# Transformer block with a routed feed-forward: a new ramp, one half tile fewer, nine shared chunks ahead of the tiles and seven behind, and the last sums shared by two engines

## The chip, the cores and the metric

One core of a Trainium2 chip. The metric is the device time of one launch in microseconds, the median of the runs. Engines are named as in the profile: PE (TensorE, PEld its weight loads), DVE (VectorE), ACT (ScalarE), POOL (GpSimd), SP (SyncE, which here only issues DMAs).

## The reference

```python
# x: 32 x 256 x 128; 16 heads of depth 8; 8 experts, d_ff 512, T = 8192 tokens
x = x + attention(layernorm(x))              # wq, wk, wv, softmax, wo, bias bo
x = x + ffn(layernorm(x))

def ffn(x):                                  # flat = x.reshape(T, D)
    probs = softmax(flat @ router_w.T)
    topk_p, topk_i = top_k(probs, 2)
    topk_w = topk_p / max(topk_p.sum(-1), 1e-9)
    combine = zeros(T, E).at[arange(T), topk_i].add(topk_w)
    out = 0
    for e in range(E):
        out = out + mlp(flat, w_fc[e], w_proj[e]) * combine[:, e:e + 1]
    return out + mlp(flat, shared_fc, shared_proj)

def mlp(x, w_fc, w_proj):
    return square(relu(x @ w_fc.T)) @ w_proj.T
```

## The kernel before, in words

The order of all work is written out by hand, engine by engine, as steps `t` with slots `h` of 0 to 15; engines meet by semaphores only.

**Attention** takes one batch of 256 rows a step. Step `t` computes the scores of batch `t` (PE, L791), their row maxima (DVE `row_max`, L1265), the transposed scores and exponentials of batch `t - 2`, and prepares batch `t + 2`: `normalise_in` (POOL, L672 to L680: centre, scale, and add the bias bo to x), transpose (L755), projections to q and k (L765, L769), and a split of q and k into three bf16 parts: `q_hi` (ACT, L1038), `qk_left` (DVE, L1260, the remainder), `qk_mid` (ACT, L1091), `qk_lo` (POOL, L687). The parts are stored to DRAM (L540, L474) and loaded back stacked (L481 for batch 0, L522 for others). The steps from `FIRST = -3` to -1 are the **ramp**: no scores yet. x comes in twelve groups (`X_GROUPS`, load_group L469): batches 0 and 1 alone, then 2 to 5, 6 to 9, 10 to 17, and seven pairs later on. `first_stats` (L1223, L1229) makes their means and variances on DVE where `RAMP_STATS` says. `route_constants` (L1373 on) casts the tables for routing at step 0 on DVE, ahead of the first row maximum.

**Routing** runs on DVE as a chain of 30 small links for each of eight groups of four batches (`link`); PE's `count` (L880 to L885) stands in the chain behind link 16, POOL's `scatter` (L654) writes the normalised rows into slots by expert behind link 28.

**Feed-forward** takes work in units `b` of 512 rows: `PRE` shared chunks, then the tiles of the experts, then the remaining `POST` shared chunks. Per unit: `turn_rows` (tiles alone, PE L937), `high`/`low` (ACT L1112, DVE L1442: the input split in two parts), `up` (PE L960), `rectify` (DVE L1474), `square` (ACT L1124), `down` (PE L976), `finish` (DVE L1506 for chunks: add to x; L1510 for tiles: times the weight). PE's order is `up(b)`, `turn_rows`, `down(b - 1)`. There are 32 tiles of 512 rows and 8 of 256; small ones stand at `j % 5 == 4`. Behind the last group's links stand the tables of tiles (`count_tiles`, `end_tiles`, `tile_experts`, `table_of_tiles`) on DVE, between the steps of chunks 4 to 6; SP reads them to load weights and rows of each tile. POOL scatters each tile's result to `pair_rows` in DRAM (L728).

**Tail.** When the last scatter has landed, SP loads, for each of 16 chunks, the two results of every token (`load_parts`, L601, three places `R`), POOL adds the two (L737) and adds the sum to x (L742), SP stores the chunk (L606). The chunks' order is `SUMS`: 0, 8, 1, 9 and so on.

## Time and profile before

| | before |
|---|---|
| median of 3 runs | 868.3 us (868.24 to 869.63) |
| the profiled execution | 869.97 us, its span 867.9 us |
| PE, PEld busy | 819.1 us (94%), 555.5 us (64%) |
| DVE, ACT, POOL busy | 714.8 (82%), 558.0 (64%), 492.3 us (57%) |
| DMA | 120.97 MB, mean 139 GB/s |
| mean granted PE clock | 0.992 |

The busy shares are means over three stages with different limits: attention up to some 505 us, the passage to the tiles up to 560, the tiles up to 811 and the tail. "Idle before" in a timeline row stands in square brackets with what ended it. A busy PE is not PE at its peak.

### The profile page before, as it was taken

Reading aid. Unit: us, or ns where it says so; the run is one execution under the profiler, and the core shown is the slowest. Engines: PE = TensorE matmul, PEld = TensorE weight load, DVE = VectorE, ACT = ScalarE, POOL = GpSimd, SP = SyncE. Lnnn points to the kernel's source line nnn. Section 1 sums busy time; section 2 is a strip of 40 time slices with the busy share of each in tenths; the row PEclk is TensorE's granted clock in tenths of the full one; section 3 lists DMA queues with packets and bytes.
Section 4 is the critical chain, followed back from the end, with each engine's and each line's share of the span. In section 5 each row is a group of like instructions: output and inputs, shape, how many; then the busy total and the mean of one; then the engine's idle time right before and its main releaser. Section 6 shows DMA issues by size and latency. Waiting matters only on the chain.

```text
span 867.9 us, 22367 instructions
## 1 busy us (share of the span) xinstructions
PE 819.1 (94%) x7600; PEld 555.5 (64%) x7600; DVE 714.8 (82%) x1806; ACT 558.0 (64%) x1164; POOL 492.3 (57%) x608
## 2 busy tenths in 40 slices
PE   2688999999999999999999997999999999999995
PEld 1233454454545555555444566899999999999995
DVE  5878999999999999999998657777777778777672
ACT  1147888888888888898888643454545545454441
POOL 6222426245676667776657774235645655564698
PEclk9999999999999999999999999999999999999998
DMA  5675545646564655556451112436555555553387
GB/s 161 145 161 125 125 112 125 147 109 150 124 157 126 138 138 125 152 127 157 127 139 52 44 40 74 143 113 180 157 170 166 178 165 159 173 162 118 104 278 232
DMA packets 108287, 120.97 MB, mean 139 GB/s; under 512 B 13008, under 2 KB 82960, under 8 KB 108176
## 3 DMA queue, kind: packets, MB, share of 16 engines
q1 hardware_dynamic: 96304, 98.29, 44.0%
q0 software_dynamic: 8704, 18.37, 6.1%
q10 hardware_dynamic: 3168, 2.88, 1.1%
q8 instruction: 63, 1.03, 0.5%
q14 instruction: 48, 0.39, 0.2%
HBM read 69.60 MB, written 49.10 MB: 137 GB/s over the span
## 4 chain that ended last, share of the span: by engine, by line
PE 82%; DVE 10%; issue 3%; POOL 2%; DMA 1%; ACT 1%; SPq 0%; POOLq 0%; DVEq 0%
PE ps_o L825 14%; PE ps_s L791 14%; PE ps_s L960 11%; PE ps_turn L976 7%; PE ps_o L976 7%; PE ps_st L976 6%; DVE neg_max L1265 4%; PE ps_st L960 4%; PE ps_st L814 3%; PE ps_shared L778 3%; PE ps_turn L765 2%; PE ps_turn L769 2%; PE ps_shared L937 2%; PE ps_turn L837 2%; PE ps_shared L860 2%
## 5 line engine op out<-in xcount | busy, mean ns | idle before, releaser
L1265 DVE TENSOR_REDUCE neg_max<-ps_s 128x2 f32<-128x512 f32 x512 | 336.7, 678 | 24.6 <-PE ps_s L791 20.3
L1052 ACT ACTIVATE prob_place<-ps_st 128x512 f32<-128x512 f32 x512 | 293.3, 602 | 52.8 <-PE ps_st L814 47.9
L728 POOL DMA_INDIRECT pair_rows<-y_place,mark_row x144 | 138.3, 960 | 126.2 <-DVE mark_row L1498 65.3
L791 PE MATMUL ps_s<-k_place,place 48*128 48x256 bf16 x1024 | 183.3, 283 | 18.6 <-DVE neg_max L1265 10.8
L814 PE MATMUL ps_st<-place,k_place 51*128 51x256 bf16 x1024 | 180.5, 276 | 0.2
L1124 ACT ACTIVATE k_place<-prob_place 128x512 f32<-128x512 f32 (+1 forms) x148 | 84.4, 597 | 107.8 <-DVE prob_place L1474 106.1
L654 POOL DMA_INDIRECT slot_rows<-row_place,choice_row x128 | 126.4, 987 | 46.8 <-issue 35.2
L825 PE MATMUL ps_o<-prob_place,v_aug 128*32 128x256 f32 x2048 | 144.7, 390 | 0.0
L791 PEld LDWEIGHTS ps_s<-k_place,place 48*128 48x128 bf16 x1024 | 66.4, 95 | 122.3 <-issue 57.1
L1474 DVE TENSOR_SCALAR prob_place<-ps_s 128x512 f32<-128x512 f32 (+1 forms) x165 | 105.9, 650 | 9.9 <-ACT k_place L1124 2.0
L960 PE MATMUL ps_s<-xT_parts,fc_parts 128*128 128x512 f32 (+1 forms) x360 | 84.5, 379 | 0.0
L825 PEld LDWEIGHTS ps_o<-prob_place,v_aug 128*32 128x32 f32 x2048 | 50.5, 109 | 51.1 <-issue 26.8
L1124 ACT ACTIVATE prob_place<-prob_place 128x512 f32<-128x512 f32 (+1 forms) x72 | 40.4, 590 | 53.5 <-DVE prob_place L1474 52.8
L687 POOL TENSOR_TENSOR qk_place<-qk_place 128x512 bf16<-128x512 f32 x32 | 37.1, 1159 | 66.5 <-ACT qk_place L1091 60.3
L814 PEld LDWEIGHTS ps_st<-place,k_place 51*128 51x128 bf16 x1024 | 63.9, 95 | 9.6 <-ACT prob_place L1052 4.1
L960 PEld LDWEIGHTS ps_s<-xT_parts,fc_parts 128*128 128x128 f32 x360 | 60.8, 189 | 9.6
L696 POOL TENSOR_TENSOR rstd<-mv,eps_sb 128x2 f32<-128x2 f32 x32 | 6.7, 208 | 91.8 <-DVE m_parts L1283 89.5
L1433 DVE TENSOR_TENSOR fc_parts<-place,fc_parts 128x512 fp32r<-128x512 f32 x40 | 27.6, 692 | 30.2 <-ACT fc_parts L1105 30.2
L976 PE MATMUL ps_o<-place,prob_place 128*128 128x128 f32 x400 | 47.0, 275 | 0.0
L976 PEld LDWEIGHTS ps_o<-place,prob_place 128*128 128x128 f32 x400 | 45.8, 192 | 0.1
L976 PE MATMUL ps_turn<-place,k_place 128*128 128x128 f32 x384 | 45.0, 275 | 0.0
L976 PEld LDWEIGHTS ps_turn<-place,k_place 128*128 128x128 f32 x384 | 43.9, 192 | 0.0
(177 smaller groups left out, 1418.3 us busy)
## 6 DMA issues: line engine op xcount, KB each, us to landing
k_parts<-qk_place SPq DMA_DIRECT2D x93, 128.0 KB
place<-q_parts SPq DMA_DIRECT2D x62, 192.0 KB, 3.7
k_place<-k_parts SPq DMA_DIRECT2D x62, 192.0 KB, 4.3
place<-in_w_fc SPq DMA_DIRECT2D x40, 256.0 KB, 3.2
place<-in_w_proj SPq DMA_DIRECT2D x40, 256.0 KB, 3.0
place<-slot_rows SPq DMA_DIRECT2D x32, 272.0 KB, 2.9
row_place<-pair_rows SPq DMA_DIRECT2D x32, 256.0 KB, 3.3
q_parts<-qk_place SPq DMA_DIRECT2D x32, 192.0 KB
```

The lines of the kernel that those rows point to most:

```text
L654: pool.indirect_dma_start(out=slot_rows, out_offset=bass.IndirectOffsetOnAxis(choice_row[:, b // U % 2, r, at:at + 1], 0), in_=rows[:, b % ...
L687: pool.tensor_tensor(qk_parts[:, b % 2, 2, :, :], qk_rest[:, :, :], qk_parts[:, b % 2, 1, :, :], ALU.subtract).then_inc(qk_lo_ready, 1)
L728: pool.indirect_dma_start(out=pair_rows, out_offset=bass.IndirectOffsetOnAxis(mark_row[:, j % V, q:q + 1], 0), in_=y[:, j % V, q, :], in_o ...
L791: done = pe.matmul(ps_s[S_BANK[h]][:, q, :], q_stack[part, b % U, h // 2, q * P:(q + 1) * P], k_stack[part, b % U, h // 2, :], start=True, ...
L814: done = pe.matmul(ps_st[h % 2][:, k, :], k_stack[part, b % U, g // 2, k * P:(k + 1) * P], q_stack[part, b % U, g // 2, :], start=True, st ...
L825: last = pe.matmul(ps_o[32 * j:32 * j + 32, 0:S], v_aug[:, b % U, k, 4 * g + j, second:second + 2, :].rearrange("p a c -> p (a c)"), probs ...
L960: last = pe.matmul(ps_h(b, f)[:, 0:n_rows], weights, xT_parts[:, b % V, a, 0:n_rows], start=n == 0, stop=n == len(PRODUCTS) - 1)
L976: last = pe.matmul(ps_y(b)[:, q, :], hid[b % V][:, f, q * P:(q + 1) * P], proj_sb[:, f, :] if j is None else proj[:, j % V, f, :], start=f ...
L1052: act.activation(probs[:, other(h) % 8, :, :], ps_st[h % 2][:, :, :], ACT.Exp, scale=SCALE).then_inc(exp_done, 1)
L1124: act.activation(hid[b % V][:, f, 0:n_rows], relu[:, f % 2, 0:n_rows], ACT.Square).then_inc(hid_done, 1)
L1265: dve.tensor_reduce(neg_max[:, b % 2, :, h], ps_s[S_BANK[h]][:, :, :], AX.X, ALU.max, negate=True).then_inc(max_done, 1)
L1474: dve.tensor_scalar(relu[:, f % 2, 0:n_rows], ps_h(b, f)[:, 0:n_rows], 0.0, None, ALU.max).then_inc(relu_done, 1)
```

## The change

Four places change.

- **Ramp.** DVE normalises batches 0 and 1 (`norm_first`) and makes their low parts (`low_first`); POOL adds their bias later. x groups 2 to 4 are issued by SP: group 2 ahead of the weights bo, wv, wo and the router's, groups 3 and 4 behind them. The statistics are dealt out anew: batches 12 to 17 in steps 0 to 5, one each, and the pairs from 18 on four steps later than before. `route_constants` moves ahead of step 0. ACT loads batch 0's keys behind `qk_mid` of batch 1.
- **Half tiles.** 7 in place of 8 (the last expert's rest takes a whole tile), at `j % 5 == 3` from 8 on.
- **Passage.** `PRE` is 9, so there are seven chunks behind the tiles. A quarter of `down(2)` stands ahead of `count`, `low(4)` and `low(5)` stand further ahead, three of chunk 3's rectifications behind the links; the banks of `ps_y` swap places.
- **Tail.** POOL adds every pair, but adds the sum to x for chunks 0 to 6 alone; DVE adds it for chunks 7 to 15 (`add_late`), between the steps of the last chunks and at the end. Seven places for pairs instead of three, four of them in the tiles' old place. The last chunk's down projection ends in two banks and is finished and stored by halves.

```diff
-PRE = 8
+PRE = 9
+    X_GROUPS = [(-3, 0, 1), (-3, 1, 2), (-3, 2, 6), (-3, 6, 10), (-3, 10, 18), (6, 18, 20), (8, 20, 22),
+                (10, 22, 24), (12, 24, 26), (14, 26, 28), (16, 28, 30), (18, 30, B)]
-    RAMP_STATS = {(-3, 8): (0, 1)}
-    RAMP_STATS.update({(-2, h): (h - 1,) for h in range(3, 9)})
-    RAMP_STATS.update({(-2, h): (h - 2,) for h in range(10, 14)})
-    RAMP_STATS.update({(-1, h): (h + 2,) for h in range(10, H)})
+    RAMP_STATS = {(-3, 8): (0, 1), (-2, 3): (2, 3), (-2, 10): (4,), (-2, 12): (5, 6, 7),
+                  (-1, 10): (8,), (-1, 13): (9, 10, 11)}
+    RAMP_STATS.update({(t, 10): (t + 12,) for t in range(6)})
+    RAMP = 2
+    RAMP_LO = {(-2, 11): 0, (-1, 11): 1}
-    BIG, SMALL = TOP_K * T // TILE, E
+    BIG, SMALL = TOP_K * T // TILE, E - 1
-    R = 3
+    R = 7
+    WHOLE = 7
+    LATE = [PRE - 2, PRE - 1] + [PRE + n for n in range(POST)]
     SUMS = []
+    for n in range(len(LATE)):
+        if n < WHOLE:
+            SUMS.append(n)
+        SUMS.append(LATE[n])
+    LATE_BEHIND = {3: (0,), 4: (1, 2), 5: (3,), 6: (4, 5)}
+    AT_LAST = (6, 7, 8)
-        return j % 5 == 4
+        return j % 5 == 3 and j > 3
-            return (s_bank[2] if b == 0 else [st_bank[1], ps_turn, ps_o][b % V])[:, :].rearrange("p (q d) -> p q d", d=D)
+            return (s_bank[2] if b == 0 else [ps_o, ps_turn, st_bank[1]][b % V])[:, :].rearrange("p (q d) -> p q d", d=D)
...
             load_group(sp, 1)
+            load_group(sp, 2)
             sp.dma_start(bo_sb[:, :], bo.rearrange("(a n) -> a n", a=1).broadcast_to([P, D])).then_inc(consts_loaded, 16)
             for w, src in ((wv_sb, wv), (wo_sb, wo), (router_sb, router_w)):
                 sp.dma_start(w[:, :], src).then_inc(consts_loaded, 16)
+            for n in range(3, 5):
+                load_group(sp, n)
...
+            for k in range(R):
+                load_parts(k)
+            for stored, loaded in ((0, 7), (None, 9), (2, None), (1, 8), (4, 11), (3, 10), (5, 12), (6, 13), (8, 15), (7, 14),
+                                   (10, None), (9, None), (12, None), (11, None), (13, None), (14, None)):
+                if stored is not None:
+                    store(stored)
+                if loaded is not None:
+                    load_parts(loaded)
+            for n in range(2):
+                store_half(n)
...
             for k in range(CHUNKS):
                 wait(pool, parts_loaded[k % R], 16 * TOP_K * (k // R + 1))
+                pool.tensor_tensor(flat(parts_in(k, 0)), flat(parts_in(k, 0)), flat(parts_in(k, 1)),
                                    ALU.add).then_inc(pair_summed, 1)
+                if whole(k):
+                    c = SUMS[k]
+                    wait(pool, pair_summed, k + 1)
+                    wait(pool, y_kept, c + 1)
+                    pool.tensor_tensor(flat(x1_chunk(c)), flat(x1_chunk(c)), flat(parts_in(k, 0)),
+                                       ALU.add).then_inc(early_added, 1)
...
+            def norm_first(b):
+                dve.wait_ge(rstd1_ready, b + 1)
+                for q in range(QB):
+                    last = dve.tensor_scalar(xn1[:, b, q, :], x1_all[:, b, q, :], mv1[:, b, q, 0:1], rstd1[:, b, q:q + 1],
+                                             ALU.subtract, ALU.mult)
+                last.then_inc(xn1_ready, 1)
+            def low_first(b):
+                dve.wait_ge(qk_mid_ready, b + 1)
+                dve.tensor_tensor(qk_parts[:, b % 2, 2, :, :], qk_rest[:, :, :],
+                                  qk_parts[:, b % 2, 1, :, :], ALU.subtract).then_inc(qk_lo_ready, 1)
+            def add_late(n):
+                c = LATE[n]
+                k = SUMS.index(c)
+                wait(dve, pair_summed, k + 1)
+                if not late_before_own(c):
+                    dve.wait_ge(y_kept, (c if c < PRE else TILES + c) + 1)
+                dve.tensor_tensor(flat(x1_chunk(c)), flat(x1_chunk(c)), flat(parts_in(k, 0)), ALU.add).then_inc(late_added, 1)
...
             rectify_piece(3, 0)
+            low(4)
+            for n in range(17, LINKS):
                 link(g, n)
+            for f in range(1, FC):
+                rectify_piece(3, f)
             finish(2)
-            low(4)
             dve.wait_ge(route_links, LINKS * GROUPS)
...
             for b in range(7, ALL):
...
+                for n in LATE_BEHIND.get(b - PRE - TILES, ()):
+                    add_late(n)
                 finish(b - 1)
-            finish(ALL - 1)
+            for n in AT_LAST:
+                add_late(n)
+            dve.wait_ge(late_added, len(LATE))
+            for n in range(2):
+                finish_half(n)
```

How the order moves, at three places. DVE in the ramp, from the fill of `k_place` to batch 0's `qk_left` (the first `TENSOR_TENSOR qk_place<-ps_turn`), before:

```order
L1240 MEMSET k_place 128x2048
L1223 BN_STATS stats<-x_all 128x6 x4
L1229 BN_AGGR mv<-stats 128x2 x2
L1223 BN_STATS stats<-x_all 128x6 x2
L1229 BN_AGGR mv<-stats 128x2 x2
L1223 BN_STATS stats<-x_all 128x6 x2
L1229 BN_AGGR mv<-stats 128x2 x4
L1223 BN_STATS stats<-x_all 128x6 x4
L1229 BN_AGGR mv<-stats 128x2 x2
L1260 TENSOR_TENSOR qk_place<-ps_turn,qk_place 128x512
```

and now, from the normalisation of batch 0 to its low part:

```order
L1300 TENSOR_SCALAR qk_place<-x_all,mv,rstd 128x128 x2
L1641 MEMSET k_place 128x2048
L1300 TENSOR_SCALAR qk_place<-x_all,mv,rstd 128x128 x2
L1280 BN_STATS stats<-x_all 128x6 x4
L1286 BN_AGGR mv<-stats 128x2 x2
L1327 TENSOR_TENSOR qk_place<-ps_turn,qk_place 128x512
L1280 BN_STATS stats<-x_all 128x6 x2
L1286 BN_AGGR mv<-stats 128x2 x2
L1306 TENSOR_TENSOR qk_place<-qk_place 128x512
```

The remainder of batch 0 stood behind the statistics of six batches and stands behind two; its low part is new on this engine.

DVE in the passage, around the last group's links (`L1442`, now `L1512`, is `low`, `L1474`/`L1544` a rectification), before:

```order
L1355 COPY row_place<-code 128x8x2 x2
L1474 TENSOR_SCALAR prob_place<-ps_st 128x512
L1358 TENSOR_TENSOR slot<-counts,next_slot 128x64
L1360 TENSOR_TENSOR of_choice<-choice,slot 128x128
L1363 TENSOR_REDUCE choice_slot<-of_choice 128x16
L1366 CAST choice_row<-choice_slot 128x16
L1368 TENSOR_TENSOR next_slot<-next_slot,counts 128x8
L1506 TENSOR_TENSOR x_all<-ps_o,x_all 128x512
L1442 TENSOR_TENSOR xT_parts<-xn2T_all,xT_parts 128x512
L1604 CAST tail_row<-next_slot 128x8
```

and now, from link 16 (`chosen`) on:

```order
L1404 TENSOR_TENSOR chosen<-choice 128x64
L1544 TENSOR_SCALAR prob_place<-ps_s 128x512
L1512 TENSOR_TENSOR xT_parts<-xn2T_all,xT_parts 128x512
L1406 TENSOR_TENSOR one_number<-top_prob 128x8
L1408 TENSOR_SCALAR one_number<-one_number 128x8
L1410 RECIPROCAL one_number<-one_number 128x8
L1412 TENSOR_TENSOR weight<-top_prob,one_number 128x16
L1416 COPY row_place<-weight 128x8x2
L1418 TENSOR_SCALAR row_place<-ids 128x8x2
L1422 COPY row_place<-code 128x8x2 x2
L1425 TENSOR_TENSOR slot<-counts,next_slot 128x64
L1427 TENSOR_TENSOR of_choice<-choice,slot 128x128
```

`low(4)` stood behind all links and the finish of chunk 2, and now stands right behind link 16.

DVE at the very end, the last two chunks, before:

```order
L1442 TENSOR_TENSOR xT_parts<-xn2T_all,xT_parts 128x512
L1506 TENSOR_TENSOR x_all<-ps_o,x_all 128x512
L1474 TENSOR_SCALAR prob_place<-ps_s 128x512 x3
L1474 TENSOR_SCALAR prob_place<-ps_st 128x512
L1506 TENSOR_TENSOR x_all<-ps_st,x_all 128x512
L1506 TENSOR_TENSOR x_all<-ps_turn,x_all 128x512
```

and now (`L1577` is `add_late`, `L1593` a finish, `L1583` a half finish):

```order
L1593 TENSOR_TENSOR x_all<-ps_turn,x_all 128x512
L1544 TENSOR_SCALAR prob_place<-ps_s 128x512 x3
L1544 TENSOR_SCALAR prob_place<-ps_st 128x512
L1577 TENSOR_TENSOR x_all<-x_all,row_place 128x512
L1577 TENSOR_TENSOR x_all<-x_all,place 128x512
L1593 TENSOR_TENSOR x_all<-ps_st,x_all 128x512
L1577 TENSOR_TENSOR x_all<-x_all,place 128x512
L1577 TENSOR_TENSOR x_all<-x_all,row_place 128x512 x2
L1583 TENSOR_TENSOR x_all<-ps_o,x_all 128x256
L1583 TENSOR_TENSOR x_all<-ps_s,x_all 128x256
```

Five adds of pair sums, which POOL did, stand between the last rectification and the end, and the last finish is in two halves.

## Rows read from the trace of the kernel before

**Rows 1.** Stretches: busy time of each engine (operations), granted clock, DMA share, GB/s.

```profile
560.00:800.00 240.00, 240.00 (x1741) 222.36 (x1740) 181.25 (x390) 123.89 (x234) 127.57 (x134) 1.00 0.54 160
...
840.00:850.00 10.00, 10.00 (x74) 9.28 (x74) 6.95 (x9) 3.49 (x7) 9.77 (x8) 1.00 0.93 296
```

**Rows 2.** Timelines of the ramp: start, duration us, engine, line, operation, tiles [idle before].

```profile
24.26 0.61 PE L791 MATMUL ps_s<-k_place,place 48*128 48x256 bf16 x4 [4.63 <-DMA k_place<-k_parts]
...
9.89 0.87 DVE L1223 BATCH_NORM_STATS2 stats<-x_all 128x6 f32<-128x128 f32 x4 [2.69 <-DMA x_all<-in_x]
...
13.43 0.66 DVE L1260 TENSOR_TENSOR qk_place<-ps_turn,qk_place 128x512 f32<-128x512 f32 x1
...
24.57 0.49 DVE L1223 BATCH_NORM_STATS2 stats<-x_all 128x6 f32<-128x128 f32 x2
...
25.25 1.63 DVE L1373 CAST first_come<-first_come_i 128x8 f32<-128x8 int32 x1
...
27.77 3.08 DVE L1265 TENSOR_REDUCE neg_max<-ps_s 128x2 f32<-128x512 f32 x5
...
41.09 0.69 DVE L1265 TENSOR_REDUCE neg_max<-ps_s 128x2 f32<-128x512 f32 x1
...
10.05 0.60 ACT L1038 ACTIVATE qk_place<-ps_turn 128x512 bf16<-128x512 f32 x1 [2.16 <-PE ps_turn L769]
...
21.42 1.79 ACTq L481 DMA_DIRECT2D k_place<-k_parts  x4
...
6.05 0.61 POOL L676 TENSOR_TENSOR qk_place<-centred,rstd 128x256 f32<-128x256 f32 x1
...
16.06 1.15 POOL L687 TENSOR_TENSOR qk_place<-qk_place 128x512 bf16<-128x512 f32 x1
```

**Rows 3.** Timelines of the passage to the tiles, PE and POOL.

```profile
524.68 0.19 PE L880 MATMUL ps_o<-chosen,earlier 128*128 128x64 bf16 x1 [1.50 <-issue]
...
526.01 5.47 PE L976 MATMUL ps_o<-proj_sb,prob_place 128*128 128x128 f32 x32 [0.78 <-ACT counts L1077]
532.86 2.34 PE L960 MATMUL ps_s<-xT_parts,sfc_parts 128*128 128x512 f32 x9 [1.38 <-DVE xT_parts L1442]
...
540.45 2.36 PE L960 MATMUL ps_s<-xT_parts,sfc_parts 128*128 128x512 f32 x9 [0.99 <-DVE xT_parts L1442]
...
560.57 2.33 PE L960 MATMUL ps_s<-xT_parts,fc_parts 128*128 128x512 f32 x9
...
549.78 0.96 POOL L654 DMA_INDIRECT slot_rows<-row_place,choice_row  x1 [0.31 <-issue]
```

**Rows 4.** Timeline of PE, the last small tile and the chunks behind it.

```profile
801.21 1.31 PE L960 MATMUL ps_s<-xT_parts,fc_parts 128*128 128x256 f32 x9
...
802.72 3.73 PE L976 MATMUL ps_turn<-place,k_place 128*128 128x128 f32 x32
...
809.05 1.95 PE L976 MATMUL ps_o<-place,prob_place 128*128 128x128 f32 x16
810.75 2.32 PE L960 MATMUL ps_s<-xT_parts,sfc_parts 128*128 128x512 f32 x9
...
817.08 2.32 PE L960 MATMUL ps_s<-xT_parts,sfc_parts 128*128 128x512 f32 x9
```

**Rows 5.** The tail: timelines of PE, DVE, POOL and SP, and the DMA queue of 811:868.

```profile
855.16 3.74 PE L976 MATMUL ps_turn<-proj_sb,k_place 128*128 128x128 f32 x32
...
820.83 0.68 DVE L1442 TENSOR_TENSOR xT_parts<-xn2T_all,xT_parts 128x512 fp32r<-128x512 f32 x1
...
820.93 1.70 POOL L737 TENSOR_TENSOR row_place<-row_place 128x512 f32<-128x512 f32 x1 [5.69 <-DMA row_place<-pair_rows]
...
863.34 1.26 POOL L742 TENSOR_TENSOR x_all<-x_all,row_place 128x512 f32<-128x512 f32 x1
...
817.34 2.96 SPq L601 DMA_DIRECT2D row_place<-pair_rows  x6
...
q1 hardware_dynamic: 13056, 12.59, 69.8%
```

More of the change, by code:

```diff
@@ L86, in build, with whole, late_before_own, kind_before @@
     STACKED = 16 * 4
+    WHOLE = 7
+    LATE = [PRE - 2, PRE - 1] + [PRE + n for n in range(POST)]
     SUMS = []
-    for n in range(max(PRE, POST)):
-        if n < PRE:
+    for n in range(len(LATE)):
+        if n < WHOLE:
             SUMS.append(n)
-        if n < POST:
-            SUMS.append(PRE + n)
+        SUMS.append(LATE[n])
+    LATE_BEHIND = {3: (0,), 4: (1, 2), 5: (3,), 6: (4, 5)}
+    AT_LAST = (6, 7, 8)
+    def whole(k):
+        return SUMS[k] < WHOLE
+    def late_before_own(c):
+        return any(LATE.index(c) in taken and r <= c - PRE + 1 for r, taken in LATE_BEHIND.items()) or c == CHUNKS - 1
+    def kind_before(k):
+        return sum(whole(i) == whole(k) for i in range(k))
     def shared_use(t, name):
@@ L713, in _ @@
                 qk_lo(t + 2)
-                if t == -1:
+                if t == -2:
                     pool.memset(k_place[:, PLACES_AT_ONCE:], TWO_ONES).then_inc(rows_filled[1], 1)
+                    for b in range(RAMP):
+                        add_bias(b)
                 for b in scatters_at(t):
@@ L1011, in _ @@
             up(3)
+            down_piece(2, 0)
             count(GROUPS - 1)
-            down(2)
-            for b in range(4, ALL + 1):
+            for q in range(1, Q):
+                down_piece(2, q)
+            up(4)
+            down(3)
+            for b in range(5, ALL + 1):
                 if b < ALL:
@@ L1023, in _ @@
         def _(act):
-            act.wait_ge(x_loaded[0], 16)
-            for n in range(2, 5):
-                load_group(act, n)
             def xnT_copy(t):
```

126 lines of the change are left out of this document (71 added, 55 removed).

## The prediction

> **What bounds the kernel now.** I read the windows first. In the stretch of the tiles TensorE is busy for 240.00 of 240.00 us, and in the tail the DMA engines are 93% busy at 296 GB/s while GpSimd is busy for 9.77 of 10 us [rows 1]. So the tiles are bound by TensorE, and only fewer columns help there; the tail has three near-bounds at once. Then I read three places where TensorE doesn't set the pace, in the timelines: the ramp, the passage from attention to the tiles, and the tail.
>
> Ramp [rows 2]: the first scores start at 24.26, after a 4.63 us wait for the keys' load. Back from there: the load is issued at 21.42, once the parts are stored; the low part is made by GpSimd at 16.06 to 17.21, the remainder by VectorE at 13.43, though ScalarE's copy was done at 10.65. VectorE stood in front of it with statistics of later batches, the first of which waited 2.69 us for x. After 24.26 the scores wait again: VectorE takes its first maximum at 27.77, behind statistics (0.7 us for one batch, 24.57 to 25.25) and integer casts, the first of which takes 1.63 us. From then a step lasts 13.3 us (27.77 to 41.09).
>
> Passage [rows 3]: TensorE waits 1.50, 0.78, 1.38 and 0.99 us, and one down projection takes 5.47 us where the same 32 pieces take 3.74 in the tail [rows 5]: part of it ran at the lower of the two clock levels, behind the waits of 1.50 and 0.78. The 1.38 and 0.99 end with VectorE's xT_parts, which stood behind chains of small routing operations. GpSimd's last scatter is issued at 549.78.
>
> Tail [rows 5]: the first load of pairs is issued at 817.34, GpSimd's first add starts at 820.93, its 32nd ends at 864.60, while TensorE is done at 858.90. The span ends at 867.9, 3.3 after the last add. So GpSimd is 5 us late against TensorE.
>
> **The change part by part.** I count from the profiled execution: span 867.9, and 869.97 as timed, 1.67 above the median of 868.3. I take the difference of spans off the median.
>
> *Ramp.* Batches 0 and 1 are normalised on VectorE, the remainder of batch 0 stands behind two batches of statistics instead of six, its low part is made by VectorE, and x groups 2 to 4 go through SP's queue, group 2 ahead of the weights. The copy of batch 0 can end at about 9.85: VectorE's pass replaces two GpSimd operations of 0.61, the second at 6.05, which is worth between 0 and 1.2, and I take 0.8. The remainder starts then if group 2 has landed by 8.5, since two batches of statistics stand ahead of it; if it lands as before, at 9.89, it starts at 11.0. I take 10.1, as the group now goes out ahead of bo, wv, wo, the router and groups 3 and 4. Then 0.65 for the remainder, 0.65 for ScalarE's copy, 0.7 for one batch of statistics that stands between, 0.7 for the low part: 12.2 against 17.21, a gain of 5.0. The load of keys on ScalarE's queue stands ahead of batch 1's second copy before and behind it now, which costs 0.6: issued at 17.0, and the scores start at 19.85. But VectorE isn't free then: batch 1's low part at 17.0 to 17.65, then the casts and memsets (2.0; they took 2.5, from 25.25 to 27.77, beside GpSimd's memset, which now comes earlier), then three batches of statistics (2.2). The first maximum is at 21.9 against 27.77: 5.9 gained. Bounds: 20.5, were VectorE free (7.3 gained), and 23.8, if the load and the casts slip as before (4.0).
> Statistics that left the ramp come back one batch a step, in steps 0 to 5 and 6 to 19, where before they ran in 2 to 17. Steps 0 and 1 are paced by VectorE's maxima, so each pays 0.7. Steps 18 and 19 are paced by TensorE; 0.15 each, between nothing and 0.7. Net: 5.9 − 1.4 − 0.3 = **4.2**, bounds 2.2 to 6.2. Moving x groups 5 to 11 four steps later costs nothing: each is read four or more steps before its batch is used, under 13 us steps.
>
> *Passage.* A ninth shared chunk is 6.33 us of TensorE (810.75 to 817.08 [rows 4]). Against that: a quarter of chunk 2's down projection moves ahead of the counting, and its result to another bank, so the count no longer holds it (1.50 and 0.78 go, and with them the cause of the slow 5.47: 1.7). low(4) now stands ahead of thirteen links and low(5) ahead of the tables (the 1.38 goes). What is late next: low(6) and low(7) still stand behind chains, so I keep two waits of 0.99; chunk 4's up projection now waits for rectify(3, 1), which moved behind the links (0.6). From 523.2 to tile 0's up projection it was 37.4, of which 29.8 is work (four chunks, a down projection of 3.5, the count 0.55, and 0.4 for turning tile 0's rows, an estimate) and 7.6 waits. Now: 36.1 of work, 2.6 of these waits, and 0.7 that I can't name, as the old rows also hold 1.2 that I did not name: 39.4. Tile 0 comes **2.0** later, bounds 0.5 (waits of 1.8) and 6.3 (the waits stay). GpSimd's scatters cover it: they end near 550 and the rows of tile 0 are needed at 562.
>
> *One half tile fewer.* Up 1.51 (801.21 to 802.72), down 1.70 (809.05 to 810.75) [rows 4], and 0.2 as an estimate for the two transposes of its rows: **3.4** off TensorE's path, which nothing else bounds there. The two added table operations (0.2 each) are in the VectorE chain above.
>
> So the last tile's down projection ends at 810.75 − 4.2 + 2.0 − 3.4 = 805.15. Call this moment L. Everything below counts from it.
>
> *Tail.* Before, L + 6.6 was the first load of pairs and L + 10.2 the first add; both hang on the last tile's scatters, which keep their order. TensorE has seven chunks instead of eight, so it is done at L + 48.15 − 6.33 = L + 41.8. GpSimd does 16 pair sums and 7 adds, VectorE 9. From 32 operations in 43.67 us, five of them stretched as the first at 820.93 (1.70 against 1.26 for the last one), an operation costs 1.30 from start to start: 23 make 29.9. **The price of moving adds to VectorE:** VectorE's L1442, 0.68 at 820.83, lies against GpSimd's first add: an SBUF-to-SBUF operation of VectorE costs GpSimd 0.44. After L + 10.2 there are 12 such (eight early enough of the nine adds, four lows): 5.3. GpSimd's last pair sum ends at L + 45.4. Then VectorE's last add 0.7, two half finishes of 0.42 (an estimate, somewhat over half of 0.68), and 3.3 to the end as before: **L + 50.2**. Seven loads at once and buffers freed by two engines: the refills are issued 9 or more us before GpSimd needs them, except those behind adds 1 and 3 of VectorE (some 7), against a landing of 3.6. The bound beside it is bandwidth: the queue has 12.59 MB in the tail [rows 5]; up to the last load it is 16 pairs of 0.524 MB and 9 stores of 0.262, 10.75 MB, at 296 GB/s 36.3 us, so L + 42.9, and the two last sums then end at L + 45.5. Both give the same end. Bounds: L + 46 (TensorE alone, with a half chunk finished and stored) and L + 53 (each lock costs the whole 0.68).
>
> The Trainium skill's page "SBUF — State Buffer", section "SBUF: two separate sides", says that a VectorE operation with two SBUF inputs and a GpSimd operation that reads SBUF lock each other out for a whole instruction. The row above shows 0.44 lost beside a 0.68 us operation, so the trace has the lock but a smaller price; by the whole instruction the twelve would cost 8.2 instead of 5.3, and the end would be L + 53.1.
>
> Sum: before, the span ended at 810.75 + 57.15. Now 805.15 + 50.2 = 855.35, 12.55 less: 868.3 − 12.55 = 855.75, **855.8 us**.
>
> **The rivals.**
> TensorE bounds the tail: GpSimd and VectorE don't disturb each other there, and DMA moves more than 296 GB/s. L + 46: 851.5. For it: the rows' 1.26 adds; against it: DMA at 93%.
> The waits of the passage stay or the ramp gives half: tile 0 comes 6.3 later, or the first maximum is at 25. 860. For it: each wait removed lay beside another; against: the three named releasers are what moves.
> The lock costs GpSimd the whole 0.68 of each of the twelve VectorE operations beside it, 8.2 in place of 5.3: 858.7. For it: the two do shut each other out at 820.9; against: only 0.44 was lost there.
> Slower: SP's queue goes in program order, and each of the nine refills waits for one engine's add before the next store may go. If GpSimd meets each refill as it is issued, it pays 3.6 (817.34 to 820.93) nine times: 32 us, 888. It decides from four of nine met so, which eats the 12.5. Against it: the margins of 7 us and more.
> The change doesn't do what it says: x group 2 lands no earlier and VectorE stays ahead of the scores by nothing, with the tail at L + 53 and the waits kept: 867 to 868, within what can't be told.
>
> **How the numbers follow.** Forecast 0.52, TensorE's tail 0.17, waits stay 0.18, lock 0.08, slower 0.03, no change 0.02. The forecast's own spread is about 3 to either side; the range takes in the second and third: 851.0 to 860.5, which leaves out the slower case, no change and the ends of two others, 2 in 10. About 0.2% (1.7 us) is what can be told from no change here. Faster 0.95, same 0.02, slower 0.03.
>
> **What would show it.** First scores near 19.9 and first maximum near 21.9; the two steps behind it near 14.0; tile 0's up projection 2 later than the ramp's gain alone would put it; the tiles' cadence unchanged, with seven half tiles; GpSimd's first sum 10.2 behind the last tile, its last 35 later, stretched operations where VectorE adds; DMA above 90% in the tail; VectorE's two half finishes as the last operations. I am wrong if the maxima wait for the second load of keys, if the lower clock level comes back in the passage, or if GpSimd is idle between its sums.

## The result, and the profile after

The changed kernel takes **854.71 us** (median of 4, 854.48 to 855.42) against 868.96 for the kernel before beside it: ratio 0.9836, 95% interval 0.9819 to 0.9853, so 14.25 us or 1.6% faster. The profiled execution took 854.48 with a span of 852.4, against 869.97 and 867.9. The forecast was 855.8, the range 851.0 to 860.5.

The ramp, in the timelines of DVE, ACT and PE (they answer to [rows 2]):

```profile
8.33 0.87 DVE L1280 BATCH_NORM_STATS2 stats<-x_all 128x6 f32<-128x128 f32 x4
...
9.96 0.69 DVE L1327 TENSOR_TENSOR qk_place<-ps_turn,qk_place 128x512 f32<-128x512 f32 x1 [0.62 <-ACT qk_place L1098]
...
17.34 0.57 DVE L1440 CAST first_come<-first_come_i 128x8 f32<-128x8 int32 x1
...
21.24 3.05 DVE L1332 TENSOR_REDUCE neg_max<-ps_s 128x2 f32<-128x512 f32 x5
...
35.03 0.69 DVE L1332 TENSOR_REDUCE neg_max<-ps_s 128x2 f32<-128x512 f32 x1
...
48.84 0.69 DVE L1332 TENSOR_REDUCE neg_max<-ps_s 128x2 f32<-128x512 f32 x1
...
15.96 0.63 ACT L1151 ACTIVATE qk_place<-qk_place 128x512 bf16<-128x512 f32 x1 [0.76 <-DVE qk_place L1327]
16.23 2.14 ACTq L512 DMA_DIRECT2D k_place<-k_parts  x4
...
19.44 0.61 PE L848 MATMUL ps_s<-k_place,place 48*128 48x256 bf16 x4 [4.87 <-DMA k_place<-k_parts]
```

Group 2 of x no longer holds VectorE (no wait ahead of 8.33), the remainder of batch 0 starts at 9.96 instead of 13.43, the scores at 19.44 instead of 24.26, the first maximum at 21.24 instead of 27.77. Steps 0 and 1 last 13.8 each.

The passage, in the timelines of PE and POOL (to [rows 3]):

```profile
518.86 0.19 PE L937 MATMUL ps_o<-chosen,earlier 128*128 128x64 bf16 x1
...
519.26 2.92 PE L1034 MATMUL ps_st<-proj_sb,prob_place 128*128 128x128 f32 x24
...
523.51 1.66 PE L1017 MATMUL ps_s<-xT_parts,sfc_parts 128*128 128x512 f32 x6 [0.62 <-DVE prob_place L1544]
...
537.37 2.35 PE L1017 MATMUL ps_s<-xT_parts,sfc_parts 128*128 128x512 f32 x9 [1.18 <-DVE xT_parts L1512]
...
544.62 2.37 PE L1017 MATMUL ps_s<-xT_parts,sfc_parts 128*128 128x512 f32 x9 [0.65 <-DVE xT_parts L1512]
...
557.75 2.32 PE L1017 MATMUL ps_s<-xT_parts,fc_parts 128*128 128x512 f32 x9
...
543.50 0.96 POOL L704 DMA_INDIRECT slot_rows<-row_place,choice_row  x1 [0.30 <-issue]
```

The count waits for nothing, the rest of chunk 2's down projection takes 2.92 for 24 pieces where 32 took 5.47, and three waits are left: 0.62 for a rectification of chunk 3, which now stands behind the links, and two for low parts. Tile 0's up projection starts at 557.75, 2.82 earlier than before.

The tail, in the timelines of PE, SP, POOL and DVE, then in windows (to [rows 4, 5] and [rows 1]):

```profile
804.92 2.30 PE L1017 MATMUL ps_s<-xT_parts,sfc_parts 128*128 128x512 f32 x9
...
844.83 1.95 PE L1034 MATMUL ps_s<-proj_sb,k_place 128*128 128x128 f32 x16
...
810.76 2.95 SPq L637 DMA_DIRECT2D row_place<-pair_rows  x6
...
814.45 1.27 POOL L792 TENSOR_TENSOR row_place<-row_place 128x512 f32<-128x512 f32 x1 [5.04 <-DMA row_place<-pair_rows]
...
845.21 2.93 POOL L792 TENSOR_TENSOR row_place<-row_place 128x512 f32<-128x512 f32 x2
...
822.96 1.75 DVE L1577 TENSOR_TENSOR x_all<-x_all,row_place 128x512 f32<-128x512 f32 x1
...
849.66 0.41 DVE L1583 TENSOR_TENSOR x_all<-ps_s,x_all 128x256 f32<-128x256 f32 x1
```

```profile
820.00:830.00 10.00, 10.00 (x77) 9.44 (x76) 9.83 (x11) 4.89 (x9) 9.84 (x8) 1.00 1.07 372
830.00:840.00 10.00, 10.00 (x65) 8.91 (x64) 9.83 (x12) 3.31 (x6) 9.84 (x8) 1.00 0.96 301
```

The last tile ends at L = 804.92. GpSimd's first sum starts at L + 9.5, its last ends at 848.14, L + 43.2; TensorE is done at 846.78, L + 41.9. A late add of VectorE takes up to 1.75 beside GpSimd, 1.55 as a mean of the nine. VectorE and GpSimd are both full from 820 to 840, and DMA moves up to 372 GB/s, more than the 296 of before.

The spans differ by 15.5: ramp and attention 5.3 (chunk 1's up projection starts at 499.85 instead of 505.17), the passage 2.5 back (557.75 − 499.85 = 57.9 against 55.4), the half tile 3.0 (L − 557.75 = 247.17 against 250.18), the tail 9.7 (852.4 − L = 47.5 against 57.15).

### The profile page after: what moved, and what is told of

It is laid out like the page before. It is cut to its first block, busy times and chain, and to the rows that moved or that the text cites. A ratio compares the mean times of both kernels' runs of the same rounds, so it can differ in the third digit from the quotient of the medians.

```text
span 852.4 us, 22266 instructions
## 1 busy us (share of the span) xinstructions
PE 814.2 (96%) x7570; PEld 550.2 (65%) x7570; DVE 724.2 (85%) x1814; ACT 555.8 (65%) x1158; POOL 477.4 (56%) x591
## 3 DMA queue, kind: packets, MB, share of 16 engines
q8 instruction: 63, 1.03, 0.5%
## 4 chain that ended last, share of the span: by engine, by line
PE 78%; DVE 12%; POOL 4%; issue 4%; ACT 1%; DMA 1%; DVEq 0%; SPq 0%; POOLq 0%
PE ps_o L882 14%; PE ps_s L848 14%; PE ps_s L1017 10%; PE ps_turn L1034 6%; PE ps_o L1034 6%; PE ps_st L1034 5%; DVE neg_max L1332 5%; PE ps_st L1017 3%; PE ps_st L871 3%; PE ps_shared L835 3%; PE ps_turn L822 2%; PE ps_turn L826 2%; PE ps_shared L994 2%; PE ps_turn L894 2%; PE ps_shared L917 1%
## 5 line engine op out<-in xcount | busy, mean ns | idle before, releaser
L784 POOL DMA_INDIRECT pair_rows<-y_place,mark_row x142 | 136.5, 961 | 128.4 <-DVE mark_row L1568 70.7
L1544 DVE TENSOR_SCALAR prob_place<-ps_s 128x512 f32<-128x512 f32 (+1 forms) x162 | 104.2, 654 | 9.2 <-ACT k_place L1184 2.3
L741 POOL TENSOR_TENSOR qk_place<-qk_place 128x512 bf16<-128x512 f32 x30 | 34.7, 1158 | 66.6 <-ACT qk_place L1151 60.4
L1034 PE MATMUL ps_o<-place,k_place 128*128 128x128 f32 x384 | 45.0, 275 | 0.0
L1034 PEld LDWEIGHTS ps_o<-place,k_place 128*128 128x128 f32 x384 | 43.9, 192 | 0.0
```

The source lines that it names most:

```text
L741: pool.tensor_tensor(qk_parts[:, b % 2, 2, :, :], qk_rest[:, :, :], qk_parts[:, b % 2, 1, :, :], ALU.subtract).then_inc(qk_lo_ready, 1)
L784: pool.indirect_dma_start(out=pair_rows, out_offset=bass.IndirectOffsetOnAxis(mark_row[:, j % V, q:q + 1], 0), in_=y[:, j % V, q, :], in_o ...
L1034: last = pe.matmul(to[:, q, :], hid[b % V][:, f, q * P:(q + 1) * P], proj_sb[:, f, :] if j is None else proj[:, j % V, f, :], start=f == 0 ...
L1544: dve.tensor_scalar(relu[:, f % 2, 0:n_rows], ps_h(b, f)[:, 0:n_rows], 0.0, None, ALU.max).then_inc(relu_done, 1)
```

## The experiments

The rest is always the changed kernel. Ratios are to the kernel before, which ran beside each set of runs on the same chip: 868.75 for the adds, the halves and the eight chunks, 870.65 for the order, the half tiles, the low parts and the first run of the old ramp, 869.08 for the others. The changed kernel itself has two medians, 854.71 from the result and 855.31 from the last set. So times of different sets can be compared to 1 or 2 us only, and what is said of smaller differences rests on the traces.

**The adds of the tail.** GpSimd makes the nine late adds itself:

```diff
+                else:
+                    ...
+                    pool.tensor_tensor(flat(x1_chunk(c)), flat(x1_chunk(c)), flat(parts_in(k, 0)),
+                                       ALU.add).then_inc(late_added, 1)
...
-                for n in LATE_BEHIND.get(b - PRE - TILES, ()):
-                    add_late(n)
...
```

> The tail alone is changed: GpSimd makes the nine late adds too, as before the change, behind its own pair sums; everything else is the changed kernel. Theory (GpSimd's chain sets the end, an operation alone costs it 1.30 from start to start, and only VectorE's four low parts still disturb it): 32 operations x 1.30 = 41.6, plus 4 x 0.44 = 1.8, from L + 9.5, so its last ends near L + 53 instead of L + 43.2, then the halves and the store: the span is 8 to 10 us longer, about 863 to 865. Rival (TensorE or the transfers set the tail, GpSimd only follows): at most 2 us longer, about 855 to 857. Rival (the lock costs a whole operation, so moving an add off VectorE saves GpSimd 0.68 and costs it 1.26): 32 x 1.26 = 40.3 + 4 x 0.68, near L + 52.5, the same side as the theory, and the mean of GpSimd's operations tells them apart.

862.72 us (ratio 0.9916, 0.9886 to 0.9946). And VectorE's nine adds cut to one element a partition:

```diff
-                dve.tensor_tensor(flat(x1_chunk(c)), flat(x1_chunk(c)), flat(parts_in(k, 0)), ALU.add)...
+                dve.tensor_tensor(x1_chunk(c)[:, 0, 0, 0:1], x1_chunk(c)[:, 0, 0, 0:1], parts_in(k, 0)[:, 0, 0, 0:1], ALU.add)...
```

> The nine late adds of VectorE take one element a partition instead of 512, with the same waits and the same place in its queue; the pairs of nine chunks are therefore missing from the output. Theory (the adds hold GpSimd off SBUF, at 0.3 to 0.45 us each): GpSimd's 23 operations take 30 to 31 us from the first start to the last end instead of 33.7, it ends about 3 earlier, near L + 40, TensorE's end at L + 41.9 takes over, and the time falls by 2 to 3, to 851.5 to 852.7. Rival (the stretch of GpSimd's operations comes from the transfers that write SBUF at 300 to 370 GB/s in the same stretch): the 23 operations stay at 33 to 34 us and the time falls by 0.5 at most, the length of the last add. Rival (whole-operation lock): 9 x 0.68 = 6.1 less, 27.6 us.

851.29 us (0.9784, 0.9757 to 0.9812). Both times lie a little below the ranges of their theories, in their direction. GpSimd's groups of operations in the tail (operation, tiles, count | busy us, mean ns | idle before): first the changed kernel, then GpSimd with all adds, then the short adds.

```profile
L792 POOL TENSOR_TENSOR row_place<-row_place 128x512 f32<-128x512 f32 x8 | 11.4, 1446 | 5.0 <-DMA row_place<-pair_rows 5.0
L792 POOL TENSOR_TENSOR place<-place 128x512 f32<-128x512 f32 x8 | 11.4, 1444 | 0.0
L798 POOL TENSOR_TENSOR x_all<-x_all,place 128x512 f32<-128x512 f32 x4 | 6.5, 1613 | 0.3
L798 POOL TENSOR_TENSOR x_all<-x_all,row_place 128x512 f32<-128x512 f32 x3 | 4.2, 1389 | 0.2
```

```profile
L792 POOL TENSOR_TENSOR row_place<-row_place 128x512 f32<-128x512 f32 x8 | 10.2, 1274 | 4.9 <-DMA row_place<-pair_rows 4.9
...
L805 POOL TENSOR_TENSOR x_all<-x_all,place 128x512 f32<-128x512 f32 x4 | 5.1, 1276 | 0.3
```

```profile
L792 POOL TENSOR_TENSOR row_place<-row_place 128x512 f32<-128x512 f32 x8 | 10.6, 1334 | 5.7 <-DMA row_place<-pair_rows 5.7
L792 POOL TENSOR_TENSOR place<-place 128x512 f32<-128x512 f32 x8 | 10.6, 1335 | 0.0
L798 POOL TENSOR_TENSOR x_all<-x_all,place 128x512 f32<-128x512 f32 x4 | 5.5, 1367 | 0.3
```

With all adds GpSimd needs 42.95 us for 32 operations (814.42 to 857.37); the last 13, which no low part of VectorE meets, take 1.28 each from start to start. With nine adds on VectorE it needs 33.69 for 23, so moving an add off it saves 1.03 of 1.28, and the add on VectorE costs GpSimd 0.25. Were it held for a whole operation of VectorE, as the rival has it, moving an add would save only 0.58 (1.26 less 0.68). With short adds it needs 31.78, of which 0.70 are two waits for loads: 31.08, so 0.29 an add by this run. What is left above 23 × 1.28 = 29.4 is 1.7 for VectorE's four low parts, 0.42 each with the short adds taken as nothing; by the run with all adds it is 2.0 (42.95 less 32 × 1.28), 0.50 each. For VectorE a short add is not nothing: it takes 0.15 between two operations of GpSimd and up to 1.22 beside one.

```profile
835.21 1.22 DVE L1577 TENSOR_TENSOR x_all<-x_all,row_place 128x1 f32<-128x1 f32 x1
...
844.29 0.15 DVE L1577 TENSOR_TENSOR x_all<-x_all,place 128x1 f32<-128x1 f32 x1
```

Both runs show GpSimd's chain as what sets the end. With all adds VectorE's halves wait for it; with short adds it ends at 846.80, TensorE at 847.22, and VectorE's last half follows TensorE at once, as the rival of TensorE's tail described it. Not all of what the short adds gain is disturbance: from GpSimd's end to the end of VectorE's last operation it takes 0.98 here and 1.93 in the changed kernel, where the last adds are whole ones. The stretch comes from VectorE and not from the transfers, which moved 364 to 373 GB/s in the run with short adds from 820 to 840.

**The two halves of the last chunk.** One bank, one add, one store:

```diff
-                to = ps_y(b) if b < ALL - 1 or q < Q // 2 else ps_last
+                to = ps_y(b)
...
-            for n in range(2):
-                finish_half(n)
+            finish_last()
```

> The last chunk's down projection goes to one bank, is added in one VectorE operation and leaves in one store; the rest is the changed kernel. From the last VectorE operation to the end of the span the trace of before had 3.3 us, the changed kernel 2.3. Theory (the smaller stores are what makes the end 1.0 shorter): 1 us longer, about 855.7, with 3.3 behind the last operation. Rival (the halves bring nothing, since both start only when the last late add is done, and the store's time does not hang on its size): within 0.3 us of the changed kernel.

855.08 us (0.9835, 0.9808 to 0.9861): the rival held, the halves bring nothing. Both start only when the last late add is done, here at 849.1:

```profile
846.73 2.35 DVE L1573 TENSOR_TENSOR x_all<-x_all,row_place 128x512 f32<-128x512 f32 x2
849.11 0.69 DVE L1578 TENSOR_TENSOR x_all<-ps_o,x_all 128x512 f32<-128x512 f32 x1
```

The whole add ends at 849.80 and the span at 852.4, 2.6 later. So most of what the end had lost against the 3.3 of before doesn't hang on the size of the store; what it hangs on stays open. (In the trace of before the 3.3 stood behind an add of GpSimd, not behind an operation of VectorE as the expectation has it.)

**Eight chunks ahead instead of nine.**

```diff
-PRE = 9
+PRE = 8
...
-    LATE = [PRE - 2, PRE - 1] + [PRE + n for n in range(POST)]
+    LATE = list(range(7, CHUNKS))
...
-    LATE_BEHIND = {3: (0,), 4: (1, 2), 5: (3,), 6: (4, 5)}
-    AT_LAST = (6, 7, 8)
+    LATE_BEHIND = {3: (0,), 4: (1, 2), 5: (3,), 6: (4, 5), 7: (6,)}
+    AT_LAST = (7, 8)
```

> Eight shared chunks ahead of the tiles and eight behind, instead of nine and seven; the order of the sums, the same nine chunks added by VectorE, the new order of the passage and the ramp stay. TensorE's work is the same in sum. Theory (forecast: GpSimd's chain counts from L, TensorE's from the work that is left): L comes 6.3 earlier if tile 0's rows are there. They were loaded at 546.6 and landed 2.7 later in the changed kernel, about 1.9 after they would be needed now, so TensorE waits about 1.9 at tile 0 and L is 4.4 earlier; the tail is then bound by TensorE, L + 48.2 plus 3 to 3.5 to the end, against L + 47.5: 0 to 1 us faster than the changed kernel, 854 to 855. Rival (the ninth chunk is what pays, since GpSimd's chain is hidden by less work behind): 3 to 5 us slower, 858 to 860. Rival (the rows come late by far more, 6 us): about 858.

854.39 us (0.9832, 0.9803 to 0.9860), no different from nine. PE's timeline shows the trade: TensorE waits for tile 0's rows, and ends later against L = 800.43.

```profile
549.33 0.66 PE L994 MATMUL ps_shared<-ident,place 128*128 128x128 f32 x4 [1.62 <-DMA place<-slot_rows]
...
847.55 1.95 PE L1034 MATMUL ps_s<-proj_sb,k_place 128*128 128x128 f32 x16
```

TensorE ends at 849.50 here against 846.78, VectorE's last operation at 849.96 against 850.07. With nine chunks TensorE is done earlier and the end hangs on the sums; with eight L is 4.5 earlier, the sums have time, and the end hangs on TensorE.

**The order of the passage as before, with nine chunks.** Parts of the edit:

```diff
-            down_piece(2, 0)
             count(GROUPS - 1)
-            for q in range(1, Q):
-                down_piece(2, q)
-            up(4)
-            down(3)
+            down(2)
...
-            low(4)
-            for n in range(17, LINKS):
-                link(g, n)
-            for f in range(1, FC):
-                rectify_piece(3, f)
             finish(2)
+            low(4)
```

> The order of the passage of the kernel before on TensorE, ScalarE and VectorE, with nine shared chunks still ahead of the tiles; ramp, half tiles and tail stay. Theory (the waits that were named go with the order): the 1.50, 0.78 and 1.38 and the slow down projection of chunk 2 come back, tile 0's up projection is 3.8 to 5 later than in the changed kernel, and the time is 858.5 to 860. Rival (each wait lay beside another, and the ninth chunk covers them): within 1.5 us of the changed kernel.

859.22 us (0.9875, 0.9859 to 0.9892). The old waits come back in PE's timeline nearly to the digit, with new ones behind:

```profile
517.23 0.19 PE L937 MATMUL ps_o<-chosen,earlier 128*128 128x64 bf16 x1 [1.49 <-issue]
...
518.57 5.47 PE L1034 MATMUL ps_o<-proj_sb,prob_place 128*128 128x128 f32 x32 [0.79 <-ACT counts L1133]
...
525.41 2.32 PE L1017 MATMUL ps_s<-xT_parts,sfc_parts 128*128 128x512 f32 x9 [1.38 <-DVE xT_parts L1511]
...
533.38 2.35 PE L1017 MATMUL ps_s<-xT_parts,sfc_parts 128*128 128x512 f32 x9 [1.39 <-DVE xT_parts L1511]
...
559.77 2.31 PE L1017 MATMUL ps_s<-xT_parts,fc_parts 128*128 128x512 f32 x9
```

From chunk 1's down projection (503.63) to tile 0's up projection it takes 56.14, in the changed kernel 52.01 (from 505.74): the new order is worth 4.1. The slow down projection is the lower clock level: the granted clock read 0.50 here from 520 to 522, as it did before from 528 to 530, and 1.00 in the changed kernel from 518 to 524.

**Eight half tiles again.**

```diff
-    BIG, SMALL = TOP_K * T // TILE, E - 1
+    BIG, SMALL = TOP_K * T // TILE, E
...
-        return j % 5 == 3 and j > 3
+        return j % 5 == 4
```

> Eight half tiles as before, at their old places in the order, with the old table operations; all else is the changed kernel. Theory: one half tile costs 3.0 to 3.4 us of TensorE ahead of L and nothing else moves, so 857.7 to 858.1. Rival (the tail is bound by what doesn't hang on L, so a later L is partly taken up there): 855 to 857.

856.96 us (0.9843, 0.9826 to 0.9859), 1.7 to 2.3 over the changed kernel and by the ratio only 0.4 to 0.6: the median lies in the rival's range. The trace does not show what the rival says. Tile 0 to L (807.66 here) takes 250.14 instead of 247.17, 2.97 more, and the tail takes nothing of it up: the span of 855.7 ends 48.0 behind L, in the changed kernel 47.5. Why the median is lower than the theory's isn't shown.

**Low parts ahead of the chains.**

```diff
...
             finish(3)
+            low(6)
             count_tiles()
             end_tiles()
             rectify(5)
-            low(6)
             finish(4)
+            low(7)
             tile_experts()
             table_of_tiles()
             rectify(6)
-            low(7)
```

> In the passage of the changed kernel the low parts of chunks 6 and 7 stand ahead of the chains that count the tiles and build their table (ScalarE's high parts go ahead of squares for it). Theory (the two waits of TensorE that are left, 1.18 and 0.65, end with these low parts alone, and tile 0's rows have 4 us of room): tile 0's up projection 1.8 earlier and the time 1.8 lower, near 852.9. Rival (the waits move to the next operation of VectorE in line, the maxima of chunks 5 and 6, which stand 0.6 later): 0 to 0.7 lower.

853.79 us (0.9812, 0.9796 to 0.9828), between theory and rival: 1.1 of the 1.8 arrives at tile 0. The two waits are gone and one of 1.01 for VectorE's rectification (the maximum with zero) has come, which stands behind the table's chain:

```profile
543.67 2.33 PE L1017 MATMUL ps_s<-xT_parts,sfc_parts 128*128 128x512 f32 x9 [1.01 <-DVE prob_place L1546]
```

**The old ramp.** Groups of x, queues, statistics, normalising and low parts as before; of the edit:

```diff
-            load_group(sp, 2)
...
-    RAMP = 2
-    RAMP_LO = {(-2, 11): 0, (-1, 11): 1}
+    RAMP = 0
+    RAMP_LO = {}
...
-                    if t == -1 and h == ACT_AT["qk_mid"] + 1:
+                    if t == -1 and h == ACT_AT["qk_hi"] + 1:
```

> The ramp of the kernel before (groups of x, their queues, the batches of statistics, the normalising and the low parts of batches 0 and 1 on GpSimd, the place of the keys' load) in the changed kernel; passage, half tiles and tail stay. Theory (the ramp's gain is on TensorE's path to the end): first maximum back near 27.8, steps 0 and 1 back to 13.3, tile 0's up projection 5.3 later, so 5 us slower, near 860; by the prediction's term it would be 4.2. Rival (the waits for x and for the keys only hid others, or later steps take the gain up): under 2 us slower, below 857.

858.05 us (0.9864, 0.9845 to 0.9884), less than the 860 of the theory and more than the 857 of its rival, though the first maximum stood at 27.35. So I ran it again beside the changed kernel itself, and beside a version that takes the statistics out of steps 0 and 1:

> The changed kernel itself once more, as the measure for the other three of this set on the same chip. 854.7 again, within 0.5. Its attention up to the third step (first maximum 21.2, steps at 35.0 and 48.8) should repeat to 0.3 us; what comes behind, up to 81, differed by up to 2.2 us between profiles of kernels with the same ramp, and should show the lower of TensorE's two levels there when it is late.

> The old ramp in the changed kernel once more, beside the changed kernel on one chip. Theory (the ramp gains 5.1 by the start of step 2, 48.84 against 53.94, and it reaches the end): 4.5 to 5.3 us over the changed kernel. Rival (TensorE runs steps 0 and 1 and the beginning of step 2 at the lower level in both kernels up to much the same moment, so who starts earlier does more of his work at the lower level and gives back a part): 3 to 3.8 us over it.

```diff
-    RAMP_STATS.update({(t, 10): (t + 12,) for t in range(6)})
+    RAMP_STATS.update({(2, 10): (12, 13), (3, 10): (14, 15), (4, 10): (16,), (5, 10): (17,)})
```

> The statistics of batches 12 and 13 move from steps 0 and 1 into step 2, those of 14 and 15 into step 3, where VectorE waits 4 us a step for TensorE's scores; the ramp itself stays. Theory (steps 0 and 1 are paced by VectorE and take 13.8 with a batch of statistics, 13.3 without): step 2 starts 1.0 earlier, near 47.8, and the time is 0.5 to 1.0 lower, 853.7 to 854.2. Rival (TensorE's lower level gives it back, or step 2 is late by the second batch): within 0.3 of the changed kernel.

Medians: 855.31 for the changed kernel (0.9838, 0.9822 to 0.9853; 0.6 more than in the result), 858.50 for the old ramp (0.9880, 0.9861 to 0.9899), 855.94 with the statistics later (0.9838, 0.9820 to 0.9855). Where the difference goes shows in the starts of VectorE's maxima, step by step:

| profile | step 0 | step 1 | step 2 | step 3 | step 4 | steps 2 and 3 |
|---|---|---|---|---|---|---|
| before | 27.77 | 41.09 | 54.38 | 71.02 | 86.67 | 32.3 |
| changed kernel | 21.24 | 35.03 | 48.84 | 65.75 | 80.85 | 32.0 |
| changed kernel again | 21.22 | 35.13 | 48.95 | 64.16 | 78.58 | 29.6 |
| old ramp | 27.35 | 40.66 | 53.94 | 69.03 | 83.58 | 29.6 |
| old ramp again | 27.07 | 40.39 | 53.68 | 68.78 | 83.33 | 29.7 |
| statistics later | 21.23 | 34.86 | 48.15 | 65.58 | 83.36 | 35.2 |

Up to step 2 everything repeats to 0.3 us. Steps 2 and 3 take 29.6 or several us more, in the same kernel. The windows say why (PE, its weight loads, DVE, ACT, POOL, then the granted clock): the changed kernel first, then it again, then with the statistics later.

```profile
60.00:65.00 5.00, 3.33 (x35) 1.33 (x36) 3.60 (x10) 3.61 (x8) 1.16 (x1) 0.81 0.47 132
65.00:70.00 5.00, 5.00 (x56) 2.19 (x54) 3.53 (x10) 3.83 (x9) 0.94 (x2) 0.85 0.56 132
```

```profile
60.00:65.00 5.00, 4.07 (x54) 1.74 (x58) 4.38 (x10) 4.32 (x10) 0.65 (x1) 1.00 0.58 161
65.00:70.00 5.00, 5.00 (x59) 2.56 (x53) 4.25 (x10) 4.06 (x10) 2.98 (x4) 1.00 0.37 89
```

```profile
60.00:65.00 5.00, 3.77 (x32) 1.29 (x32) 3.19 (x7) 2.54 (x6) 0.03 (x1) 0.57 0.58 161
65.00:70.00 5.00, 5.00 (x37) 1.90 (x34) 2.93 (x8) 3.29 (x7) 0.09 (x1) 0.50 0.68 142
```

TensorE went down to the lower of its two levels (1.2 GHz) for a while, behind a wait of 0.79 for ScalarE that stands in every one of these profiles, with and without the fall. In the changed kernel sixteen matmuls on the probabilities then took 1.69; in the second profile of it, without the fall, they took 1.07:

```profile
62.79 1.69 PE L882 MATMUL ps_o<-prob_place,v_aug 128*32 128x256 f32 x16
```

```profile
62.04 1.07 PE L882 MATMUL ps_o<-prob_place,v_aug 128*32 128x256 f32 x16
```

Between profiles without it the ramp is worth 4.75 at step 4 (83.33 against 78.58) and 4.7 at the end (spans of 855.0 and 850.3), as the theory has it. The medians give 3.2, as the rival has it, and the means of the spans (856.6 of four, 852.6 of five) 4.0. The rival's reason doesn't hold: it has TensorE return to the upper level at much the same moment in both kernels, but its matmuls on the scores go from 0.39 to 0.28 at 54.88 in the changed kernel again and at 59.63 with the old ramp again, 4.75 later, just as the steps are.

```profile
59.63 0.28 PE L843 MATMUL ps_s<-k_place,place 48*128 48x256 bf16 x1
```

What differs is the fall behind that. Of the eleven profiles with the new ramp, all experiments counted, nine have it (steps 2 and 3 take 31.4 to 35.2) and two have not (29.6 and 29.8); of the three with the old ramp one has it, that of the kernel before (32.3). So the earlier start may make the low level likelier, but so few profiles don't settle it. The statistics gain 0.8 up to step 2, and the time shows nothing of it; the profile of that run has the longest spell at the lower level.

**Both improvements together.** The statistics as above, the low parts as before that, with two things more: ScalarE's high part of chunk 7 stands between the squares of chunk 5, and VectorE's first maximum of chunk 6 ahead of the table.

```diff
...
             finish(4)
+            low(7)
             tile_experts()
+            rectify_piece(6, 0)
             table_of_tiles()
-            rectify(6)
-            low(7)
+            for f in range(1, FC):
+                rectify_piece(6, f)
```

> The statistics later as in the run beside it, and the low parts of chunks 6 and 7 ahead of the chains as in the earlier run on the passage, now with ScalarE's high part of chunk 7 between the squares of chunk 5 and VectorE's first maximum of chunk 6 ahead of the table. There the earlier run still had TensorE wait 1.01 at chunk 7's up projection. Theory: that wait falls to 0.4 or less, tile 0's up projection comes 1.6 earlier than in the changed kernel counted from chunk 1's down projection, and with the statistics the time is 2 to 2.6 lower than the changed kernel's, 852.1 to 852.7. Rival (tile 0's rows or the squares of chunk 6 take over as the wait): 1 to 1.5 lower.

855.32 us (0.9835, 0.9818 to 0.9852), no gain, though in the profile the passage did what was expected: 50.19 from chunk 1's down projection (506.97) to tile 0's up projection, 1.8 less than the changed kernel, and no wait stands ahead of chunk 7's up projection, though its first nine pieces take 2.75 where others take 2.3. This profile lost that in steps 2 and 3, which took 34.1; that the other executions lost it there too isn't shown. The lowest time of a version that leaves nothing out is that with the low parts alone, 853.79, and its four executions (853.6 to 854.2) lie below eight of the nine of the changed kernel. But it was not measured beside the changed kernel, and the intervals of their ratios overlap (0.9796 to 0.9828 against 0.9819 to 0.9853), so that it is faster isn't shown. The last passage without the moved statistics was not tried.

## Why the prediction was right, and where it missed

**Ramp: the mechanism held, the size is between.** The remainder started at 9.96 (10.1), scores at 19.44 (19.85), the first maximum at 21.24 (21.9). The 0.6 for the keys' load behind batch 1's second copy was not paid: it went out at 16.23, 0.27 after that copy began. Steps 0 and 1 lost 0.5 each to a batch of statistics, not 0.7. That makes 5.5 by step 2, above the 4.2. Between the profiles of before and after, 5.3 of it arrive at chunk 1's up projection, since both had a spell at the lower level in steps 2 and 3, worth 2.7 and 2.4. Against the old ramp in the same kernel only 3.2 (medians) to 4.7 (profiles) arrive at the end. So the step that failed is the one that carried the gain unchanged through the rest of attention: in place of that, steps 2 and 3 run at a level of TensorE's clock that differs from execution to execution.

**Passage: +2.0 forecast, +2.5 in the trace.** The 1.50, 0.78, the slow 5.47 and the 1.38 went with the order, and the old order brings them back (4.1). Two waits for low parts stayed, 1.18 and 0.65 where I had 0.99 twice, and the 0.6 for the rectification came as 0.62. The waits were thus 0.15 less than forecast; the excess lies in the work or in pauses that I didn't name, and where is open. That GpSimd's scatters cover the shift held for nine chunks; with eight they would be 1.62 late.

**Half tile: 3.0 in place of 3.4.** The up and down projections of a half tile took 1.52 and 1.70 as counted. The missing 0.4 is spread over the other tiles: from one half tile's up projection to the next, five tiles take 30.59 on average (611.82 to 795.37) where they took 30.54 before (587.46 to 801.21). Why isn't known.

**L** came out at 804.92 for 805.15, since the ramp's 1.1 more in this profile pays for 0.9 less in the two terms behind it.

**Tail: L + 47.5 in place of L + 50.2, the term that was mis-sized.** Three parts make up the 2.7. The first sum came at L + 9.5, not 10.2, as the first load went out at L + 5.8, not 6.6. GpSimd's 23 operations took 33.69, not 35.2: alone one costs 1.28 (1.30 forecast), but a late add of VectorE costs GpSimd 0.25 to 0.29 and a low part 0.42 to 0.50, where I took 0.44 for all twelve from the one row that showed a low part. Behind GpSimd's end came 4.3, not 4.8, and here two errors offset each other in part: VectorE's last add ended 1.15 behind GpSimd, not 0.7, and from the last operation to the end it took 2.3, not 3.3. The bandwidth bound, L + 42.9 for the last load at 296 GB/s, was no bound: 372 GB/s were moved. The two half finishes were the last operations, as forecast, but bring nothing.

**How close the time came is in part luck.** The spans fell by 15.5 where the sum has 12.55, nearly 3 us off; the medians fell by 14.25, as the profiled execution of before lay 1.0 above its median; and the forecast was taken off 868.3, where the kernel before had 868.96 beside the changed one. So the time is off by 1.0 only.

**Rivals.** TensorE does not bound the tail: the end came 5.6 behind it; it would without the adds' disturbance (851.29 in the run with short adds, the rival's 851.5). Of the waits of the passage those that the order was to remove went. GpSimd was never idle between its sums, so the refills on SP's queue came in time. The whole-operation lock fell: 23 operations of 1.28 and twelve of VectorE's thirteen (nine adds, four low parts) of 0.68 one after another are 37.6 us, and they were done in 33.69. The two do slow each other, VectorE's add from 0.68 to 1.75, GpSimd's operation from 1.27 to 1.60 or 1.72, but they overlap in part. The Trainium skill's page "SBUF — State Buffer", section "SBUF: two separate sides", has each hold the other off for a whole instruction. For VectorE the rows agree, as the short adds show (up to 1.22 in place of 0.15); for GpSimd they show a smaller price, and the measurement decides.

## What to carry to other kernels

Moving part of a chain to a second engine is worth the work that leaves the first engine minus what the second takes back by disturbing it: here 1.28 less 0.25 to 0.29 an add. Price that disturbance for each kind of operation, and ask what waits beside the bound you relieve: the ninth chunk and the two halves moved the end of TensorE's work, and the end of the kernel hung on another chain. A gain early in a kernel counts in full only if what follows runs at the same clock, so compare such edits by milestones ahead of and behind the place where the level changes, over several executions.
